# Feed-forward of a three-part transformer block: second expert added in the first one's bank, stacked tail halves, masks of the next chunk made in the present one

## The diff under test

1. The up and gate products of a hidden tile get one bank each, U and G. TensorE accumulates the base product and the first expert's low-rank product there; ScalarE reads silu's input straight from U, and VectorE weighs G by the expert's weight straight from the bank. Then TensorE adds a "step" (second expert minus first, made with the mask `EX_D`) to the same bank, and both are read again. The additions of base and low-rank parts on VectorE and the copies of the base products fall away; the sum of the two experts moves from GpSimd to VectorE, and the low parts of `um` go to GpSimd.
2. In the tail the low halves of `hid` and `mixed` are written into partitions 64 to 127 beside the high halves in 0 to 63, so a tail's product takes two matmuls instead of three.
3. Masks, spreads (four instead of six: EX_M1, EX_D, EX_C1, EX_C2), low-rank products and `um` of chunk c + 1 are made in slots of chunk c (m = 1 to 4), with `spread` and `um` held twice; the layer norm's transposes go to m = 4, and the previous chunk's tail and `down_b` to m = 0 and 1 of the next chunk.
4. The weights are laid out and split by hidden tile: four blocks ahead of the chunks, three in the first chunk's m = 0 to 2.

The core of the diff; of the functions of the feed-forward mostly the new lines are shown, as the lines that they replace stand in the kernel above:

```diff
+OFF_ROUTE = 0
+OFF_A = KT * EXPERTS
+BLOCK0 = OFF_A + KT * 2 * ER
+BLOCK = 1152
+AT_UP, AT_GATE, AT_LORA_UP, AT_LORA_GATE, AT_DOWN_A, AT_DOWN = 0, 256, 512, 640, 768, 896
+TAIL_LORA_UP, TAIL_LORA_GATE, TAIL_DOWN_A, TAIL_DOWN, TAIL_DOWN_B = 256, 384, 512, 640, 896
+FFN_COLS = BLOCK0 + HT * BLOCK
+SPLITS = 1 + HT
...
+U, G, S0, S1, D1, D2, OUT0, OUT1 = range(8)
+MASK_BANK, SPREAD_BANKS = S0, [S1, S0, S1, S0]
+FIRST_MASK_BANK, FIRST_SPREAD_BANKS = D1, [D2, D1, D2, D1]
+LN_BANKS = [(U, G), (S0, S1), (D1, D2), (OUT0, OUT1)]
+LOGIT_BANKS = [U, G, D2, U]
...
-DRAIN_SPLIT_AT, DRAIN_SPLITS = 3, 5
+DRAIN_SPLIT_AT, DRAIN_SPLITS = 3, EARLY_SPLITS
...
+            def um_low_part(g, s):
+                pool.wait_ge(um_high, 4 * g + s + 1)
+                low(pool, um_l[:, g % 2, s], part_sum[:, s % 2], um_h[:, g % 2, s]).then_inc(um_low, 1)
+            def hid_low_part(g, m, j):
+                pool.wait_ge(hid_high, 2 * stage(g, m) + j + 1)
+                low(pool, hid_l[:, j], hid[:, j], hid_h[:, j]).then_inc(hid_low, 1)
+            def mixed_low_part(g, m):
+                pool.wait_ge(mixed_high, stage(g, m) + 1)
+                low(pool, mixed_l[:], mixed[:], mixed_h[:]).then_inc(mixed_low, 1)
+            def ffn_chunk(f, c):
+                g = CHUNKS * f + c
+                ahead = c < CHUNKS - 1
+                for m in range(FULL):
+                    if f == 0 and c > 0 and m == 2:
+                        layer_norm(CHUNKS + c - 1)
+                    if ahead and m == 4:
+                        um_low_part(g + 1, UM_GATE)
+                        um_low_part(g + 1, UM_GATE_STEP)
+                    hid_low_part(g, m, 0)
+                    if ahead and m == 3:
+                        um_low_part(g + 1, UM_UP)
+                        um_low_part(g + 1, UM_UP_STEP)
+                    if c == 0 and EARLY_SPLITS + m < SPLITS:
+                        split_ffn(f, EARLY_SPLITS + m)
+                    hid_low_part(g, m, 1)
+                    mixed_low_part(g, m)
...
-                    split_ffn(f, n)
+                if f == 0:
+                    for n in range(1, EARLY_SPLITS):
+                        split_ffn(f, n)
                 router(f)
-                for n in range(EARLY_SPLITS, SPLITS):
-                    split_ffn(f, n)
-                ffn_chunk(4 * f, 0, f, True)
-                if f == 0:
-                    ffn_chunk(1, 1, f, False)
-                for c in range(2 - f, CHUNKS):
-                    ffn_chunk(c + 4 * f, c, f, False)
+                for s in range(4):
+                    um_low_part(CHUNKS * f, s)
+                for c in range(CHUNKS):
+                    ffn_chunk(f, c)
...
+            def mask_high_part(g, bank):
                 act.wait_ge(mask_turned, g + 1)
...
+            def first_setup(g):
+                mask_high_part(g, FIRST_MASK_BANK)
+                for e in (EX_M1, EX_D):
+                    keep_spread(g, e, FIRST_SPREAD_BANKS)
+                um_high_part(g, UM_UP)
+                um_high_part(g, UM_UP_STEP)
+                keep_spread(g, EX_C1, FIRST_SPREAD_BANKS)
+                um_high_part(g, UM_GATE)
+                um_high_part(g, UM_GATE_STEP)
+                keep_spread(g, EX_C2, FIRST_SPREAD_BANKS)
+            def silu(g, m, j):
+                rows, bank = (P, U) if m < FULL else (TAIL, G)
+                x = stage(g, m)
+                act.wait_ge(up_done, 2 * x + j + 1)
+                need(act, hid_done, 2 * x - 1 + j)
+                act.activation(up_act[0:rows, j], ps[0:rows, bank, :], ACT.Silu).then_inc(silu_done, 1)
+            def hid_high_part(g, m, j):
+                rows = P if m < FULL else TAIL
+                x = stage(g, m)
+                act.wait_ge(hid_done, 2 * x + j + 1)
+                need(act, hid_used, 2 * x - 1 + j)
+                act.activation(hid_h[0:rows, j], hid[0:rows, j], ACT.Copy).then_inc(hid_high, 1)
+            def mixed_high_part(g, m):
+                rows = P if m < FULL else TAIL
+                x = stage(g, m)
+                act.wait_ge(mixed_done, x + 1)
+                need(act, mixed_used, x)
+                act.activation(mixed_h[0:rows], mixed[0:rows], ACT.Copy).then_inc(mixed_high, 1)
+            def dm_high_part(g):
+                act.wait_ge(dm_raw, g + 1)
...
+            def ffn_chunk(f, c):
+                g = CHUNKS * f + c
+                ahead = c < CHUNKS - 1
                 for m in range(HT):
+                    if ahead and m == 4:
+                        um_high_part(g + 1, UM_GATE)
+                        um_high_part(g + 1, UM_GATE_STEP)
+                    silu(g, m, 0)
+                    if ahead and m == 1:
+                        mask_high_part(g + 1, MASK_BANK)
+                    if ahead and m == 2:
+                        keep_spread(g + 1, EX_C1, SPREAD_BANKS)
+                    if f == 0 and c > 0 and m == 4:
+                        layer_norm_high(CHUNKS + c - 1, c - 1, (S0, S1))
+                    if m < FULL:
+                        silu(g, m, 1)
+                        hid_high_part(g, m, 0)
                     else:
+                        hid_high_part(g, m, 0)
+                        silu(g, m, 1)
+                    if ahead and m == 1:
+                        keep_spread(g + 1, EX_M1, SPREAD_BANKS)
+                        keep_spread(g + 1, EX_D, SPREAD_BANKS)
+                    if ahead and m == 2:
+                        keep_spread(g + 1, EX_C2, SPREAD_BANKS)
+                    if ahead and m == 3:
+                        um_high_part(g + 1, UM_UP)
+                        um_high_part(g + 1, UM_UP_STEP)
+                    if c == 0 and EARLY_SPLITS + m < SPLITS:
+                        split_ffn(f, EARLY_SPLITS + m)
+                    hid_high_part(g, m, 1)
+                    if c > 0 and m == 0:
+                        dm_high_part(g - 1)
+                    mixed_high_part(g, m)
+                if not ahead:
+                    dm_high_part(g)
...
+            def pad_mask(g, c):
+                need(dve, mask_turned, g)
+                dve.tensor_copy(cm_pad[:, :, 0:MASK_ROWS], cm[:, ds(CT * c, CT), :]).then_inc(cm_padded, 1)
+            def mask_low_part(g, bank):
+                dve.wait_ge(mask_high, g + 1)
+                low(dve, maskT_l[:], ps[:, bank, :], maskT_h[:]).then_inc(mask_low, 1)
+            def mask_low_rank(g, s):
+                dve.wait_ge(low_rank, 2 * g + s // 2 + 1)
+                dve.wait_ge(spread_kept, 4 * g + s % 2 + 1)
+                need(dve, um_low, 4 * g + s - 1)
+                dve.tensor_tensor(part_sum[:, s % 2], ps[:, S1 if s < UM_GATE else S0, :], spread[:, g % 2, s % 2],
+                                  ALU.mult).then_inc(um_raw, 1)
+            def weigh_gate(g, m, j):
+                x = stage(g, m)
+                need(dve, mixed_done, x)
+                if m == 0:
+                    dve.wait_ge(spread_kept, 4 * g + EX_C1 + j + 1)
+                if m < FULL:
+                    if m > 0:
+                        dve.wait_ge(hid_low, 2 * FULL * g + 2 * m - 1 + j)
+                    dve.wait_ge(gate_done, 2 * FULL * g + 2 * m + j + 1)
+                    dve.tensor_tensor(hid[:, j], ps[:, G, :], spread[:, g % 2, EX_C1 + j], ALU.mult)\
+                        .then_inc(gate_weighed, 1)
+                else:
+                    dve.wait_ge(hid_low, 2 * FULL * g + 2 * m - 1 + j)
+                    dve.wait_ge(up_done, 2 * x + j + 1)
+                    dve.tensor_tensor(hid[0:TAIL, j], ps[TAIL:2 * TAIL, G, :], spread[TAIL:2 * TAIL, g % 2, EX_C1 + j],
+                                      ALU.mult).then_inc(gate_weighed, 1)
+            def hidden(g, m, j):
+                rows = P if m < FULL else TAIL
+                x = stage(g, m)
+                dve.wait_ge(gate_weighed, 2 * x + j + 1)
+                dve.wait_ge(silu_done, 2 * x + j + 1)
+                dve.tensor_tensor(hid[0:rows, j], up_act[0:rows, j], hid[0:rows, j], ALU.mult).then_inc(hid_done, 1)
+            def mix(g, m):
+                rows = P if m < FULL else TAIL
+                x = stage(g, m)
+                dve.wait_ge(hid_done, 2 * x + 2)
+                if m > 0:
+                    dve.wait_ge(mixed_low, FULL * g + m)
+                else:
+                    need(dve, tail_low, 3 * g)
+                dve.tensor_tensor(mixed[0:rows], hid[0:rows, 0], hid[0:rows, 1], ALU.add).then_inc(mixed_done, 1)
...
+            def tail_hid_low(g, j):
+                dve.wait_ge(hid_high, 2 * stage(g, FULL) + j + 1)
+                low(dve, hid_h[TAIL:P, j], hid[0:TAIL, j], hid_h[0:TAIL, j]).then_inc(tail_low, 1)
+            def tail_mixed_low(g):
+                dve.wait_ge(mixed_high, stage(g, FULL) + 1)
+                low(dve, mixed_h[TAIL:P], mixed[0:TAIL], mixed_h[0:TAIL]).then_inc(tail_low, 1)
+            def dm_part(g, j):
+                dve.wait_ge(hid_used, 2 * stage(g, FULL) + j + 1)
+                if j == 0:
```

(213 more changed lines are left out.)

452 lines of the change are left out of this document (93 added, 359 removed).

## The program it belongs to

```python
def _L0_ffn_ref(x, gate_w, w_up, w_gate, w_down, up_A, up_B, gate_A, gate_B, down_A, down_B):
    gate_logits = jnp.einsum('bsd,ed->bse', x, gate_w)
    topw, sel = jax.lax.top_k(gate_logits, TOP_K)              # TOP_K = 2 of 8 experts
    topw = jax.nn.softmax(topw.astype(jnp.float32), axis=1).astype(x.dtype)
    ...
    base_up = xt @ w_up.T                                      # hidden size 704
    base_gate = xt @ w_gate.T
    for e in range(NUM_EXPERTS):
        c = jnp.sum(jnp.where(sf == e, wf, 0.0), axis=1)
        lo_up = LORA_ALPHA * (xt @ up_A[e].T @ up_B[e].T)      # rank 16
        lo_gate = LORA_ALPHA * (xt @ gate_A[e].T @ gate_B[e].T)
        h_e = jax.nn.silu(base_up + lo_up) * (base_gate + lo_gate)
        ch = c[:, None] * h_e
        mixed_h = mixed_h + ch
        lora_down = lora_down + LORA_ALPHA * (ch @ down_A[e].T @ down_B[e].T)
    out = mixed_h @ w_down.T + lora_down
...
x = x + 0.5 * _L0_ffn_ref(_layernorm(x), ...)
x = x + _L0_attn_ref(_layernorm(x), ...)
x = x + 0.5 * _L0_ffn_ref(_layernorm(x), ...)
```

## The kernel as it stood

| quantity | value |
|---|---|
| median of three runs | 1540.08 us (1540.04 to 1540.51) |
| profiled execution: its time, its span | 1538.69 us, 1536.9 us |
| granted TensorE clock, mean | 0.99 |
| TensorE busy | 1443.2 us (94%) |
| VectorE, ScalarE, GpSimd busy | 1148.8, 946.2, 808.4 us (75%, 62%, 53%) |
| first feed-forward | about 0 to 289 us |
| attention | about 289 to 1282 us |
| second feed-forward | about 1282 to 1537 us |
| chain that ended last | PE 78%, DVE 12%, issue 5%, POOL 2%, ACT 2% |

### Its profile

The page is one execution under the profiler, slowest core; times in us unless marked ns, Lnnn a source line. Parts: engine busy times, 40 slices in busy tenths (PEclk is TensorE's granted clock), DMA queues, the critical chain, the costliest instruction groups (busy, mean ns, idle before and its releaser), DMA issues.

```text
span 1536.9 us, 25917 instructions
## 1 busy us (share of the span) xinstructions
PE 1443.2 (94%) x8992; PEld 1273.1 (83%) x8992; DVE 1148.8 (75%) x2536; ACT 946.2 (62%) x1951; POOL 808.4 (53%) x731
## 2 busy tenths in 40 slices
PE   5799999789999999999999999999999987999998
PEld 4678778679899899989989998998999875878776
DVE  7778878877776777777777767777767777787786
ACT  4444544577776777677677667767777644444443
POOL 4636346355556555555555555555555533633644
PEclk9999999999999999999999999999999998999999
DMA  4000000200000000000000000000000020000000
GB/s 165 1 0 1 0 1 1 69 8 8 15 8 9 14 8 8 15 1 14 16 1 9 22 1 8 22 2 8 8 1 1 4 108 1 1 14 1 14 14 14
DMA packets 10832, 23.67 MB, mean 15 GB/s; under 512 B 849, under 2 KB 4945, under 8 KB 10577
## 3 DMA queue, kind: packets, MB, share of 16 engines
q1 hardware_dynamic: 10704, 22.04, 4.4%
HBM read 19.94 MB, written 2.10 MB: 14 GB/s over the span
## 4 chain that ended last, share of the span: by engine, by line
PE 78%; DVE 12%; issue 5%; POOL 2%; ACT 2%; DMA 0%; DVEq 0%; POOLq 0%; ACTq 0%
PE ps L1179 23%; PE ps L1181 22%; PE ps L1180 22%; PE ps L1469 9%; DVE ps L1109 2%; DVE up_act L966 2%; DVE pT_l L309 1%; DVE hid L981 1%; POOL w_l L309 1%; DVE hid L976 1%; ACT up_act L656 1%; DVE x_sb L910 1%; DVE base_gate L951 1%; DVE stats L812 0%; PE ps L1280 0%
## 5 line engine op out<-in xcount | busy, mean ns | idle before, releaser
L581 POOL TENSOR_SCALAR probs<-probs,inv_sum 128x128 f32<-128x128 f32 (+7 forms) x256 | 212.3, 829 | 385.6 <-DVE inv_sum L1065 385.5
L1109 DVE CUSTOM_DVE_ANT_0 ps<-ps,causal 128x128 f32<-128x128 f32 (+7 forms) x256 | 194.9, 761 | 212.4 <-PE ps L1181 210.7
L759 ACT ACTIVATE probs<-ps,neg_max 128x128 f32<-128x128 f32 (+7 forms) x256 | 189.1, 739 | 74.6 <-DVE neg_max L1109 74.5
L309 DVE TENSOR_TENSOR pT_l<-ps,pT_h 128x512 fp32r<-128x512 f32 (+3 forms) x384 | 200.6, 549 | 3.4 <-ACT pT_h L738 3.2
L738 ACT ACTIVATE pT_h<-ps 128x512 fp32r<-128x512 f32 (+3 forms) x384 | 174.2, 490 | 39.0 <-PE ps L1469 36.5
L570 POOL TENSOR_TENSOR rot_sin<-swapped,rope 128x512 f32<-128x512 f32 x128 | 165.2, 1290 | 55.7 <-ACT swapped L715 52.8
L1469 PE MATMUL ps<-ident,probs 128*128 128x128 f32 x1152 | 171.1, 276 | 23.4 <-DVE pT_l L309 19.2
L1180 PE MATMUL ps<-pT_l,v_h 128*128 128x256 f32 (+1 forms) x640 | 180.1, 281 | 0.0
L1181 PE MATMUL ps<-pT_h,v_l 128*128 128x256 f32 (+1 forms) x640 | 180.0, 281 | 0.0
L1179 PE MATMUL ps<-pT_h,v_h 128*128 128x256 f32 (+1 forms) x640 | 178.7, 279 | 1.2 <-DVE oA_l L309 1.2
L309 POOL TENSOR_TENSOR hid_l<-hid,hid_h 128x512 fp32r<-128x512 f32 (+1 forms) x88 | 114.2, 1297 | 99.3 <-ACT hid_h L658 99.3
(11 more groups left out here) (183 smaller groups left out, 4328.5 us busy)
## 6 DMA issues: line engine op xcount, KB each, us to landing
w_raw<-attn_w SPq DMA_DIRECT2D x32, 256.0 KB, 2.6
w_in<-ffn_w SPq DMA_DIRECT2D x10, 744.0 KB, 9.1
x_sb<-x_in SPq DMA_DIRECT2D x4, 512.0 KB, 5.5
out<-x_sb SPq DMA_DIRECT2D x4, 512.0 KB, 2.9
rope<-rope_w SPq DMA_DIRECT2D x1, 1024.0 KB, 7.2
expand_raw<-expand_w SPq DMA_DIRECT2D x2, 384.0 KB, 12.3
```

The costliest lines, as they stand in the source:

```text
L309: return eng.tensor_tensor(dst, src, high.bitcast(F32), ALU.subtract)
L581: pool.tensor_scalar(probs[s % 4][:, 0:n], probs[s % 4][:, 0:n], inv_sum[:, s % 4:s % 4 + 1], 1.0, ALU.mult, ALU.mult).then_inc(probs_read ...
L759: act.activation(probs[t % 4][:, 0:a * n].rearrange("p (a n) -> p a n", a=a), view, ACT.Exp, bias=neg_max[:, t % 4:t % 4 + 1], scale=-1.0, ...
L1109: dve.tensor_tensor_reduce(out=view, in0=view, in1=causal[:, SEQ - a * n:].rearrange("p (a n) -> p a n", a=a), scale=-SCALE, scalar=HUGE, ...
```

## A guess before measuring

TensorE's matmuls were taken to set the pace. Savings of 26 us at transitions, 11.5 us at starts and router, 3 us of other matmuls and 5 us at ends, 45.5 us, less 1.5 us for waits, gave 1496 us (1484 to 1508).

## Measured

Change in run time: -2.2%.

The changed kernel takes 1505.78 us (median of four runs, 1505.07 to 1506.33), the kernel before 1540.06 us in the same comparison: a ratio of 0.9778, with a 95% interval of 0.9761 to 0.9795, so 34.3 us less. The profiled execution's span went from 1536.9 to 1504.2 us.

The account below looks back on a forecast made before the run.

Parts of the forecast that it names:

- The chunk's period: In a chunk, 8 fewer matmuls (1.9 us) and hidden masks and tail: about 54.3 us, 4.4 us less, 26 us over six transitions.
- VectorE has slack: In each hidden tile, VectorE's load of about 4.4 us of 8.3 us leaves slack, so few new waits are expected.
- 1.5 us for new waits: Deduction of 1.5 us from the 45.5 us sum for the few new waits expected on VectorE.
- The two starts: First chunk of either feed-forward: four GpSimd weight pieces (8.3 us) no longer precede um's low part; 5 us saved each.
- the 5 us for each start: Part taken of 8.3 us of weight pieces, masks being ready only some 3 us before that wait ends.
- The two ends: At the ends of the feed-forwards, shorter chains after the last product save some 5 us.
- ahead of the two routers: Weight split leaving the second router's path: 1.5 us saved.
- The opposite case: Shared banks bind: TensorE waits for silu or weighing in 88 expert halves, 55 us back, about 1551 us; chance of slower 0.03.

## Review

### Why the prediction was right on the direction and the middle, and too hopeful at both ends

The forecast was 1496 us, between 1484 and 1508 us; it was 1505.8 us. Faster, and inside the range, with 34 us gained where 44 were expected. The middle of the feed-forwards came out as forecast; the start and the end of each did not, and a larger gain ahead of the routers than was forecast hid part of that.

**The main cause of the gain** is that TensorE, which sets the pace, has less to do and no longer waits between chunks. The change takes matmuls worth 7.5 us from each feed-forward, and TensorE's idle time in the middle of them fell by 9.2 and 7.8 us: 32.0 us in all. The first part was tested: with eight matmuls of 512 columns put back at each of six transitions the kernel took 1518.8 us, 13 us more, and a chunk's period grew by 1.85 us, their full time. The second part is read from the traces. In a chunk of the second feed-forward the kernel before idled 2.9 us: by the starts of its matmuls 1.0 us at the low part of the tail's `hid`, 0.7 us at the update of x, 0.5 us within the mask products and 0.4 us at the first sum for silu. In the changed kernel 0.2 us of that are left. So the masks were the smaller part of this wait, and moving the tail and the update behind running work the larger. The masks still have to be hidden in the new order: with masks, spreads and low-rank products made at their own chunk's start the kernel took 1565.7 us, 60 us more.

**The chunk's period was right.** The forecast was about 54.3 us after 58.75 us, from eight matmuls and 3 us of idle time; the mask transposes of neighbouring chunks now start 54.16 us apart.

**"VectorE has slack" was wrong as a price of the removed additions.** The prediction counted them as worth nothing in themselves and took off 1.5 us for new waits. The new waits did not come: 0.4 us for three chunks' worth. But the relief was needed. With three additions for each full tile put back, the kernel took 1528.6 us with both inputs in SBUF and 1528.7 us with one in a bank, 23 us more each time, although VectorE was then busy only 84 of 110 us; TensorE waited for it some 2 us in a chunk, at the tail and at `dm_l`. In the kernel before, VectorE did eight operations for a full tile and TensorE idled only the 2.9 us of a chunk named above; now it does five, and the next chunk's masks and the last chunk's tail beside them. So the parts of the change are not simply terms of a sum. What the same additions would cost without the moved work was not measured.

**The two starts were mis-sized.** They were to save 10 us (5 us each), since four weight pieces of 8.3 us stood ahead of a low part of `um` on GpSimd, though the prediction itself had the masks ready only some 3 us before that wait ended. TensorE's idle time in the first 24 us went from 13.1 to 12.7 us and from 11.0 to 11.5 us: nothing. (The first silu does come 3.6 and 3.4 us earlier after the router's first reduction; four spreads fewer, at 0.43 us each in that stretch, are 1.7 us of it.) Two things were missed. In the kernel before only the fourth low part was made by GpSimd, and TensorE waited for it just 0.6 us in either feed-forward. What the pieces did cost lay elsewhere: VectorE's three low parts, 0.69 us each when alone, took 1.6 to 2.3 us beside them, and TensorE waited 2.5 us there (first feed-forward; start, duration).

```profile
46.73 1.64 DVE L309 TENSOR_TENSOR um_l<-up_act,um_h 128x512 fp32r<-128x512 f32 x1
48.29 2.24 DVE L309 TENSOR_TENSOR um_l<-hid,um_h 128x512 fp32r<-128x512 f32 x1
50.45 2.27 DVE L309 TENSOR_TENSOR um_l<-up_act,um_h 128x512 fp32r<-128x512 f32 x1
```

And the change gives all four to GpSimd, which after its second reduction takes up no instruction for 7.0 to 7.2 us, and then needs 1.27 us for each; TensorE waits 3.4 and 4.4 us for them. With these low parts on VectorE in the first chunks alone, the kernel took 1504.2 us beside 1508.7 us, and the first silu came 2.0 and 2.5 us earlier. The term that failed is the 5 us for each start: it priced the pieces by their place ahead of one low part, and put the move of the other three to GpSimd at nothing.

**The two ends were wrong in sign.** They were to save 5 us by shorter chains; TensorE's idle time in the last 16 us grew by 3.4 and 3.5 us, and from the last tail's first silu to the end of the feed-forward it takes 14.9 us in both, where it took 12.4 and 13.1 us. Three things make up the difference. The chain after the second silu did become 0.6 us shorter, compared at the same spacing of matmuls (9.5 after 10.2 us). But in the tail both experts now share one bank, so the second expert's products wait until the first has been read, and 1.4 us of down products stand ahead of them: the two silus of the last tail stand 4.2 us apart, where with a bank for each expert they were 2.2 and 2.9 us apart. And TensorE's last 256-column matmuls start 0.21 us apart in the changed kernel's profile, with a granted clock of 0.79 over the last 16 us, where the kernel before had 0.12 us and 1.00; that is another 1.2 us at each end. In a second profile of the changed kernel the slow spacing came at the second end only. With those down products moved behind the second expert's in the last chunk alone, the silus were 2.8 us apart, and the kernel took 1503.9 us beside 1508.7 us; the trace places 1.3 and 1.2 us of that at the two ends, at equal spacing of the matmuls.

**What made up for it in part:** 5.7 us ahead of the two routers, where 1.5 us were forecast. The first router's reduction came 3.4 us earlier, and that is not firm: with the same code ahead of it, it came at 33.6 to 33.7 us in four profiled executions of the changed kernel and its variants and at 36.7 to 37.0 us in four, against 37.05 us in the one of the kernel before. It goes with whether GpSimd's next weight piece meets VectorE's last normalisation (2.6 to 2.7 us when it does not, 5.0 to 5.1 us when it does, 6.15 us in the kernel before). Ahead of the second, TensorE no longer waits 1.5 us for a weight piece and 1.0 us for the copy of the spread matrices. Another 2.1 us are matmuls that now start before the two reductions.

**The opposite case**, a wait of TensorE for silu or the weighing in each of 88 expert halves, did not come about: nine matmuls between the two products of a bank are enough while VectorE keeps up. With three more additions for each tile it no longer does, though even then the waits come at two or three points of a chunk and not in every half.

What stays open: what each moved piece is worth by itself. The variant with masks at their own start loses 9.9 us at a transition, while the kernel before idled 2.9 us for each (8.6 us in the middle of the second feed-forward, three transitions), as it had other products to fill the time; the 60 us are therefore the price of that variant and not of the old order. Open is also how often the later reduction and the slower clock at the ends come: they lengthen an execution by some 3 us and by 1.2 us an end, which is as much as some of the differences read here.

### What to carry to other kernels

Where one engine paces a stage, count its instructions in a period and compare that with the period: the rest is the most that moving work behind it can bring, and here the sum was right to 0.2 us. Then see by the starts of its instructions where that rest lies, before crediting it to one chain. An engine with almost a quarter of its time free may still be unable to take more, so put work back before calling its removal worthless. Price the two ends of a pipeline on their own, by what the new order leaves to run under the last chain, and ask of a wait behind some work whether the engine could have begun earlier without it. Before a difference of a few microseconds is explained, see whether the same code shows it from one execution to the next.

### What the runs showed of the hardware

- GpSimd starts its next ordinary instruction 7.0 to 7.2 us after the end of the second reduction across partitions, in both kernels and both feed-forwards (39.04 to 46.00 us before; 35.68 to 42.64 us after), whether a weight piece or `um` follows. In the variants where such an instruction follows it is 6.7 to 7.6 us.
- An addition on VectorE with two inputs in SBUF takes 0.69 us alone, but up to 3.06 us while GpSimd works on SBUF: here it ends with GpSimd's long subtraction (the changed kernel's first chunk, timeline of VectorE and of GpSimd). With one input in a bank it never took more than 0.69 us.

```profile
52.82 3.06 DVE L992 TENSOR_TENSOR mixed<-hid 128x512 f32<-128x512 f32 x1
```
```profile
52.19 3.14 POOL L295 TENSOR_TENSOR w_l<-w_in,w_h 128x1152 fp32r<-128x1152 f32 x1
```

  The Trainium skill's page "SBUF — State Buffer" (section "SBUF: two separate sides") describes a pair of ports that VectorE, with two SBUF inputs, and a GpSimd instruction that reads SBUF take as an exclusive lock for a whole instruction. These two rows agree: VectorE's addition ends at 55.88 us, 0.55 us after GpSimd's subtraction.
- VectorE's normalisation, with one tensor input in SBUF (128x256), is stretched in the same way: 0.40 us alone, up to 2.8 us when GpSimd's subtraction of a weight piece runs beside it. In the four executions in which the second large piece starts at 20.9 to 21.2 us, the first router's reduction comes 3.0 to 3.3 us later than in the four in which it starts at 21.4 to 21.8 us.
- Short waits can cost TensorE more than themselves. In the variant with masks at their own start, waits of 1.6 and 0.5 us were followed by matmuls 0.43 us apart instead of 0.23 us, and of 9.9 us lost at a transition only some 6 us were waits. At the end of the changed kernel, after a wait of 2.6 us, the 256-column matmuls start 0.21 us apart instead of 0.12 us; with the same wait in another run they did not.
